# Filler products, copies of V, turns of group 3 and the banks of the first K rows: one reordering of a fused convolution and LoRA kernel's head

## What was changed

It lowers the fillers from 18 to 14; puts the K rows of groups 0 and 1 into the two banks of psY instead of psV, and drops the waits for V's copies in front of them; issues the window loads 4 to 7 ahead of the load of x of group 5; makes turns 0 to 4 of group 3 on VectorE; puts the copy of V of group 1 ahead of three turns of group 0, and the state copy of group 1 ahead of V's copy of group 2; puts the sines of groups 3 and 4 further ahead on ScalarE; and makes the powers of group 3 on VectorE ahead of the two lambda products.

```diff
@@ -40,7 +40,7 @@
 SLOTS = 32
 NT = B // 2
 
-WARM = 18
+WARM = 14
 WARM_GAP = 3
 WARM_TILE = 2
 PI = 3.141592653589793
@@ -303,7 +303,7 @@
         YQ = G // 2
 
         def k_bank(q):
-            return psV[:, k_at[q] % 2, 0:2 * Q]
+            return psY[:, 1 - q, 0:2 * Q] if q < 2 else psV[:, k_at[q] % 2, 0:2 * Q]
 
         def states(q):
             return st[:, SLOT[q] * G:SLOT[q] * G + G, :, :]
@@ -371,9 +371,9 @@
             store_row(2)
             load_toep(1)
             load_toep(2)
-            load_x(5)
             for i in range(4, HD):
                 load_window(i)
+            load_x(5)
             load_x(6)
             load_x(7)
             store_row(3)
@@ -479,7 +479,8 @@
 
                 pe.wait_ge(pows_ready, gen_at[q] + 1)
                 pe.wait_ge(coef_ready, 4)
-                pe.wait_ge(v_ready, (v - ND_DIR) * 2 + 2)
+                if q > 1:
+                    pe.wait_ge(v_ready, (v - ND_DIR) * 2 + 2)
                 if k_at[q] > 1:
                     pe.wait_ge(krow_ready, k_at[q] * 3 - 3)
                 for c in range(G):
@@ -489,11 +490,10 @@
                                    pows[PB[q]][:, c, 0:Q], start=True, stop=True)
                 mm.then_inc(k_made, 1)
 
-            def make_k_direct(q, v):
+            def make_k_direct(q):
 
                 pe.wait_ge(pows_ready, gen_at[q] + 1)
                 pe.wait_ge(lag_ready, 1)
-                pe.wait_ge(v_ready, (v - ND_DIR) * 2 + 2)
                 if k_at[q] > 1:
                     pe.wait_ge(krow_ready, k_at[q] * 3 - 3)
                 for c in range(G):
@@ -560,13 +560,14 @@
             make_v(1, 0)
             inject(1)
             make_v(2, 0)
-            make_k_direct(0, 2)
+            make_k_direct(0)
             make_k(1, 2)
             inject(2)
-            make_v(3, 2)
+            make_v(3, 0)
             inject(3)
             make_k(2, 3)
             make_k(3, 3)
+            pe.wait_ge(krow_ready, 6)
             direct(0, 0)
             direct(0, 1)
             make_v(4, 4)
@@ -769,23 +770,23 @@
             act.wait_ge(lag_args, 2)
             act.activation(lag_arg[:], lag_arg[:], ACT.Sin, scale=TWO_PI).then_inc(lag_act, 1)
             sines(2)
+            copy_v(1)
             turns(0, range(5, G))
-            copy_v(1)
-            turns(3, range(0, 2))
+            turns(3, range(5, 7))
             sines(0)
-            turns(3, range(2, G))
+            turns(3, range(7, G))
+            copy_u(1)
             copy_v(2)
-            copy_u(1)
+            sines(3)
             k_rows(0)
             k_rows(1)
-            sines(3)
             copy_u(2)
             copy_v(3)
             turns(4)
             k_rows(2)
+            sines(4)
             copy_u(3)
             k_rows(3)
-            sines(4)
             take_y(0, 0)
             turns(5, range(0, 4))
             act.activation(bias_in, bias_in, ACT.Identity,
@@ -953,6 +954,16 @@
             def col(k, n=1):
                 return tmp[:, k * H:(k + n) * H]
 
+            def some_turns(q, part):
+
+                if gen_at[q] > 2:
+                    dve.wait_ge(pows_ready, gen_at[q] - 2)
+                for c in part:
+                    some = mark(dve.tensor_scalar(turn[gen_at[q] % 3][:, c, :], cst[:, C_J + 1:C_J + NJ],
+                                                  rate[:, q * G + c:q * G + c + 1], cst[:, C_OFF:C_OFF + 1],
+                                                  ALU.mult, ALU.add))
+                dve.wait_ge(dve_step, some)
+
             def wrap(q):
 
                 dve.wait_ge(turn_ready, gen_at[q] + 1)
@@ -1160,13 +1171,14 @@
             powers(0)
             dve.wait_ge(dve_step, parts)
             dve.tensor_tensor(coef_lag[:, 0:HD, :], lag_whole[:, 0], lag_whole[:, 1], ALU.subtract).then_inc(lag_ready, 1)
+            some_turns(3, range(0, 5))
             wrap(3)
             magnitude(3)
             rotation(3)
+            powers(3)
             dve.wait_ge(act_param, 2)
             dve.tensor_tensor(lam_own[:], s_own, eq, ALU.mult).then_inc(lam_ready, 1)
             dve.tensor_tensor(lam_cross[:], s_cross, eq, ALU.mult).then_inc(lam_ready, 1)
-            powers(3)
             dve.wait_ge(lam_ready, 2)
             dve.wait_ge(zeros_stored, 32)
```

## The computation

```python
# x [32, 64, 1024] f32; lens [32]; slots [32]
dt = exp(log_dt); A = -exp(log_A_real) + 1j*A_imag; dtA = A*dt[:, None]
Ct = Cc * (exp(dtA) - 1) / A
K  = 2 * einsum('hn,hnl->hl', Ct, exp(dtA[:, :, None]*arange(L))).real
y  = irfft(rfft(x, 2L) * rfft(K, 2L))[..., :L] + x*D[:, None]      # causal convolution
x  = x + y * (arange(L) < lens[:, None])[:, None, :]
h  = einsum('bti,bir->btr', x, lora_A[slots])
x  = x + x @ W.T + b + 2 * einsum('btr,bro->bto', h, lora_B[slots])
```

## Where the time went without the edit

| | us |
|---|---|
| median of 3 runs | 331.84 |
| the profiled execution's own time | 331.9 |
| its span in the profile | 330.0 |
| TensorE busy | 312.8 (95%) |
| VectorE busy | 231.4 (70%) |
| ScalarE busy | 187.2 (57%) |
| filler products on TensorE (18, two records each) | from 10.98 to 21.69 |

### Profiler output for the unedited kernel

The page is one execution under the profiler, slowest core; times in us unless marked ns, Lnnn a source line. Parts: engine busy times, 40 slices in busy tenths (PEclk is TensorE's granted clock), DMA queues, the critical chain, the costliest instruction groups (busy, mean ns, idle before and its releaser), DMA issues.

```text
span 330.0 us, 5322 instructions
## 1 busy us (share of the span) xinstructions
PE 312.8 (95%) x1800; PEld 262.6 (80%) x1800; DVE 231.4 (70%) x344; ACT 187.2 (57%) x321; POOL 4.5 (1%) x18
## 2 busy tenths in 40 slices
PE   0699999999999999999999999999999999999996
PEld 0588899998898898787788788788788788788784
DVE  6997898888999998999882582583573573573500
ACT  5999888889897986506607407307308308308202
POOL 0400000000000000000000000000000000000000
PEclk9999999999999999999999999999999999999999
DMA  7900789308902261213421422422422412413003
GB/s 250 425 17 4 224 272 389 140 0 286 351 6 64 64 218 39 99 38 119 174 80 73 173 73 82 165 71 92 163 63 101 165 52 111 157 50 120 7 0 127
DMA packets 23382, 42.10 MB, mean 128 GB/s; under 512 B 2616, under 2 KB 14280, under 8 KB 21962
## 3 DMA queue, kind: packets, MB, share of 16 engines
q1 hardware_dynamic: 23222, 41.69, 35.7%
q10 hardware_dynamic: 148, 0.26, 0.2%
HBM read 33.48 MB, written 8.46 MB: 127 GB/s over the span
## 4 chain that ended last, share of the span: by engine, by line
PE 72%; DVE 13%; ACT 11%; issue 3%; DMA 1%; DVEq 0%; ACTq 0%
PE psU L632 19%; PE psU L627 18%; PE psU L651 18%; PE psU L473 3%; PE psY L611 2%; PE psU L643 2%; ACT turn L673 2%; PE psY L546 2%; PE psY L551 2%; DVE sx L1027 2%; ACT sx L711 2%; ACT x L740 2%; DVE st L1029 2%; PE psY L516 1%; ACT sx L710 1%
## 5 line engine op out<-in xcount | busy, mean ns | idle before, releaser
L632 PE MATMUL psU<-w_hi,xs_lo 128*128 128x512 f32 x256 | 64.5, 398 | 0.0
L651 PE MATMUL psU<-w_lo,xs_hi 128*128 128x512 f32 x256 | 63.6, 395 | 0.0
L627 PE MATMUL psU<-w_hi,xs_hi 128*128 128x512 f32 x256 | 62.4, 395 | 0.1
L898 ACT ACTIVATE res<-psU 128x512 f32<-128x512 f32 x32 | 17.5, 595 | 77.4 <-PE psU L643 77.2
L627 PEld LDWEIGHTS psU<-w_hi,xs_hi 128*128 128x128 f32 x256 | 48.0, 188 | 12.1 <-issue 0.5
L651 PEld LDWEIGHTS psU<-w_lo,xs_hi 128*128 128x128 f32 x256 | 48.2, 188 | 11.5
L632 PEld LDWEIGHTS psU<-w_hi,xs_lo 128*128 128x128 f32 x256 | 47.4, 188 | 12.5 <-issue 1.6
L1263 DVE TENSOR_TENSOR xs_lo<-xt,xs_hi 128x1024 fp32r<-128x1024 f32 x16 | 19.6, 1225 | 34.2 <-ACT xs_hi L873 33.7
L1253 DVE TENSOR_TENSOR zt<-x,mask 128x1024 f32 (+1 forms) x15 | 30.0, 2002 | 1.4 <-DVE xt L1256 1.2
L546 PE MATMUL psY<-x,toep 128*128 128x256 f32 x96 | 29.1, 385 | 0.8 <-ACT x L740 0.8
L551 PE MATMUL psY<-st,pows 128*128 128x224 f32 x96 | 26.1, 354 | 0.1
(11 more groups left out here) (147 smaller groups left out, 400.5 us busy)
## 6 DMA issues: line engine op xcount, KB each, us to landing
x<-xT SPq DMA_DIRECT2D x8, 1024.0 KB, 8.7
xt<-xB SPq DMA_DIRECT2D x16, 512.0 KB, 3.9
out<-res SPq DMA_DIRECT2D x32, 256.0 KB, 2.1
window<-kdir SPq DMA_DIRECT2D x8, 512.0 KB, 6.3
toep<-kpad SPq DMA_DIRECT2D x7, 512.0 KB, 3.9
w_raw<-wT SPq DMA_DIRECT2D x1, 2048.0 KB, 8.4
w_raw<-wT SPq DMA_DIRECT2D x2, 1024.0 KB, 11.5
a_raw<-loraA SPq DMA_DIRECT2D x32, 64.0 KB, 2.1
```

Of the source, the lines that this page charges most:

```text
L627: pe.matmul(acc(u, cols), xs_hi[u][:, c, :], w_hi[:, c, cols], start=(c == 0), stop=False)
L632: pe.matmul(acc(u, cols), xs_lo[u][:, c, :], w_hi[:, c, cols], start=False, stop=False)
L651: pe.matmul(acc(u, cols), xs_hi[u][:, c, :], w_lo[:, c, cols], start=False, stop=False)
```

## A guess before measuring

TensorE was taken as the bound from about 34 us, so the gain was what the head brings forward: 331.84 - 1.5 + 0.1 = 330.4 us, range 329.6 to 331.7.

## On the chip

The kernel needs nearly the same time, 0.37% less.

| | before | after |
|---|---|---|
| median, us | 331.94 (331.80 to 332.82, 7 runs) | 330.69 (330.55 to 331.00, 7 runs) |
| ratio | | 0.9963, 95% interval 0.9953 to 0.9972 |
| the profiled execution's own time | 331.9 | 331.0 |
| its span | 330.0 | 329.2 |
| VectorE / ScalarE busy | 231.4 / 187.2 | 232.5 / 185.3 |

The change is worth 1.25 us (0.9 to 1.6 by the interval). The profiled execution of after was the slowest of its seven, so its trace shows 0.8 us of span, not all of it. The linear stage starts at 130.14 us in the kernel before, in the sixteenth slice and not behind the thirteenth.

The account below looks back on a forecast made before the run.

Parts of the forecast that it names:

- TensorE is the bound from 34 us on: From about 34 us to the end TensorE sets the time; its recorded idle after 30 us is 0.8 + 0.8 + 0.6 + 0.2 us.
- Copies of V ahead, and K products without their waits: Head: injection 1 and V of group 2 about 1.2 us sooner, injection 2 1.6 us sooner.
- Fewer fillers add nothing of their own: Head: four fewer fillers end near 19.4 us and only allow the earlier copy of V, which the sine then holds.
- Five turns on VectorE for 0.8 us: Group 3: five turns cost 0.8 us on VectorE; its powers come near 33.0 us, 1.5 us sooner.
- The window order takes away a 0.2 us wait: TensorE after 30 us: issuing the windows ahead of x of group 5 removes a 0.2 us wait.
- The 0.8 us wait on the copy of y: TensorE after 30 us: this 0.8 us wait stays as before.
- 0.1 us for the sine of group 4: ScalarE: that sine now waits for its shift on VectorE, a loss of 0.1 us; the state copy behind it is not urgent.
- The way to the other side: Head: shorter fillers or a 0.9 us gap drop TensorE's clock, costing over 2.5 us, ending near 333.0; slower given 0.09.
- 1.5 us from the powers and the scan: Head: products of group 3 and the first scan start about 1.5 us early, the whole gain before the 0.1 us loss.

## Afterwards

### Why the time came out near the forecast, and which of its steps failed

**What made the kernel faster.** The full change took 330.69 us against 331.94. Its main cause is that ScalarE got through the head sooner: its first swap for the scan (the copy that exchanges the two halves of a state) started 0.9 to 1.1 us earlier, counted from the arrival of the parameters (43.9 to 44.1 us against 45.0, in the full change, in the same with 18 fillers again, and in the same with the windows loaded first), and from that swap to the start of the linear stage every one of eight traces but one had 81.26 to 81.28 us. Two feeders had to be early together: the powers of group 3, whose products lead to the first y, and the state copy of group 2, which starts the first scan. Both came 1.1 us sooner. With the five turns put back on ScalarE the powers were as early, but the scan started 0.9 us later and the time was 331.85 us beside 332.17, 0.9 us of the 1.25 lost. With the two orders of copies put back it was the same: scan 1.0 us later, 331.65 us beside 332.11, 0.8 us lost. With the K rows of groups 0 and 1 put back into psV, and their waits for V's copies, the scan started 0.6 us later and 0.4 us was lost (331.30 beside 332.17). The early powers in the kernel before, without the rest, gave no gain (332.50 against 332.11 us): the swap came only 0.24 us sooner, and the sine ahead of the K rows made these so late that TensorE waited 1.8 us for a window. So the parts do not add: losing one of them costs up to three quarters of the whole. An early scan with late powers was not run; that it would gain little is read from the kernel before, where ScalarE's copy of the first y, ahead of the swap, waited 1.30 us for a direct product:

```profile
45.55 0.60 ACT L740 ACTIVATE x<-psY 128x512 f32<-128x512 f32 x1 [1.30 <-PE psY L516]
```

**"TensorE is the bound from 34 us on": this step failed.** It was read from how little TensorE waited (2.4 us in 300). Between 45 and 109 us ScalarE and VectorE, feeding each other, were the bound, and TensorE followed them with about a microsecond of slack. In the trace of the changed kernel TensorE started the direct products of the fifth window at 52.01 us, behind a 0.78 us wait; with the windows loaded ahead of the Toeplitz tiles it started them at 51.03. At 84 us both stood 36.16 us behind ScalarE's first swap: the microsecond came back as waits of 0.39 and 0.76 us for ScalarE, where the changed kernel waited 0.39, and the time was the same (330.94 us beside 332.17, a gain of 1.23 against 1.25). The chain that ended last, of the kernel before, had said so: between its TensorE rows at 40.80 and 109.86 us it lists ScalarE, VectorE and issue times alone (start, us, what).

```profile
40.80 4.73 PE psY L516 x32
45.55 0.60 ACT x L740
...
109.11 0.70 DVE st L1029
109.82 0.04 issue
109.86 0.65 PE psY L551 x2
```

**Copies of V ahead, and K products without their waits: right.** Injection 1 was forecast 1.2 us sooner and came 1.04 sooner (22.87 against 23.91 us), 1.16 counted from the parameters. Injection 2 was forecast 1.6 us sooner and came 1.43 sooner (29.32 against 30.75), 1.55 counted from the parameters.

**Fewer fillers add nothing of their own: held, as far as the medians tell.** The 14 fillers ended at 19.31 us (forecast near 19.4), and V's copy followed the sine at once. With 18 fillers again the kernel took 331.04 us beside 332.17, 0.1 us from the full change. Four of its eleven runs were 0.6 to 1.2 us above that median, though, so the shorter run may guard against executions in which the fillers end late; a kernel with 14 fillers, the one with the turns back on ScalarE, also had four such runs, so this stays open.

**Five turns on VectorE for 0.8 us: mis-sized.** They took 1.36 us, 0.26 apart and 0.34 each; the estimate had taken a 128x128 operation between fp32 tiles, and these write int32. With that the powers came 0.96 us sooner, not 1.5, and the scan likewise 0.97 sooner and not 1.5. This term was 0.56 us too small, the largest miss of the sum. On ScalarE the same turns stand 0.38 us apart and last 0.48. The Trainium skill, "ScalarE: Activation LUTs", section "What ACT_TABLE_LOAD costs", gives 186 ns plus 0.833 ns per element plus about 93 ns for each pointer operand, with about 93 ns of overlap; an estimate from it is 479 ns each and 386 apart for 128 elements with two such operands, and the trace agrees (481 ns each).

**The window order takes away a 0.2 us wait: wrong, and of no effect.** In the profiled execution the wait grew to 0.78 us. The first windows were issued no sooner than before (34.29 against 34.22 us; the K rows stood behind the sine), while TensorE came sooner. With 18 fillers and the same loads in the same order there was no wait, so its size is that of one execution. It did not matter, since TensorE had the slack. The 0.8 us wait on the copy of y, which was to stay, was 0.39 us behind the window wait and 0.76 us in the traces with 18 fillers and with the windows loaded first, which had no window wait: it is what was left of the slack. Moving x of group 5 behind the windows does look like a guard: with the K rows a microsecond late the direct products waited 1.8 us where x stood ahead of the windows, and not at all where it stood behind them. These two kernels differ in more than that order, so this is only suggested.

**0.1 us for the sine of group 4.** ScalarE stood idle for 1.13 us in front of it. In the full change this cost at most little, since the first y was not ready sooner (ScalarE waited another 0.29 us for it); where the scan was late it passed the delay on (a 2.05 us wait with the copies put back). A kernel with that sine alone put back was not tried.

**The way to the other side did not come.** TensorE was idle for 1.14 us behind the shorter filler run; the granted clock stayed at 1.00, and V of group 1 took 2.02 us against 1.95.

The forecast number, 330.4 us, lies 0.3 us from the measured one. Its size rests on the right event (the head's work of group 3 coming early) carried to the end by the wrong engine; had TensorE been the bound as said, the profiled execution would have kept only the 0.13 us of lead that was left at 52 us. That it lies so near is in part luck: it took 1.5 us from the powers and the scan, which came 1.1 us sooner counted from the parameters, while the measured gain of 1.25 us (0.9 to 1.6) is a little more than that.

### What to carry to other kernels

An engine that is 95% busy and hardly waits can still be following: move one of its inputs a microsecond and see whether the end moves, or look for a distance that stays the same in every trace and ask from which engine's event it runs. Where two chains of nearly equal length meet, a part that shortens one can be worth nothing alone, and undoing a part of a change that shortened both can cost most of it (0.9 and 0.8 of 1.25 us here); a single undo then shows that a part is needed, not what it is worth. A price for a new instruction should be taken from a row with the same types at both ends.

### What the runs showed of the hardware

A tensor-scalar on VectorE from a 128x128 fp32 tile to int32 lasted 0.34 us, and five in a row started 0.26 us apart, against 0.22 and 0.14 us for one of the same shape between fp32 tiles. The new one also reads from an odd element of its row and takes its scalars from memory, so which of these costs the 0.12 us is open.

TensorE's first filler products stand further apart than the later ones, 4 records per microsecond of 0.63 us each against 6 or 7 of 0.38 us. The point where this changes moved between executions that started within 0.2 us of each other: about 16 us in the kernel before, 15 us after the change, 14 us in the changed kernel with 18 fillers. The column of the granted clock reads 1.00 on both sides of it. The Trainium skill, "TensorE: Matmul & The Clock Gate", section "What's actually happening", says that the clock is low by default, that activity releases it, and that the point of release varies from run to run; the varying point agrees with these traces, but with the column at 1.00 throughout no row here shows that the spacing is the clock's.
